# Normalising from the bank ahead of the second route, spatial queries split from the bank, and changed orders

### What is the reference?

```python
x = x + gnn(xn, ...) + performer(xn, ...)          # performer ends in "out @ Wo"
pooled = x.mean(axis=1)                            # x is layer-normalised ahead of the block
h = gelu(pooled @ router_w1.T + router_b1)
route = softmax(h @ router_w2.T + router_b2)
idx_s, idx_t = argmax(route[:, :4]), argmax(route[:, 4:])
xn = layernorm(x, norm_s); xt = layernorm(x, norm_t)
q, k, v = split(xn @ sp_in_w[idx_s].T + sp_in_b[idx_s]); q = q * 64 ** -0.5
# spatial attention, temporal attention with idx_t, cross attention, MLP
```

### What does the change do?

The graph's output is added to X tile by tile; X then enters the bank of `per_o` through a matmul with the identity, and the normalisation reads its statistics and its input from that bank, while ScalarE copies the bank to X later. The token sums come from matmuls with a column of ones. The variance of the normalised tile is computed from the first normalisation's variance and factor. The turned tiles of the block's input come ahead of the router's second product. The spatial query's high and low parts are taken from the bank with the bias alone, and the factor 0.125 goes into the weight and bias of the spatial keys. The weights `per_v` and `graph` change places, `per_o` is split earlier, and the roundings behind the attention heads, the work at the opening and two calls within attentions are put in other orders.

```diff
-WEIGHTS = (["mix_v", "mix_k", "mix_q", "gnn", "mix_p", "ffn_q", "ffn_k", "ffn_v", "ffn_o", "graph",
-            "per_v", "per_k", "per_q", "per_o", "sp_q", "sp_k", "sp_v", "tm_q", "tm_k", "tm_v",
+WEIGHTS = (["mix_v", "mix_k", "mix_q", "gnn", "mix_p", "ffn_q", "ffn_k", "ffn_v", "ffn_o", "per_v",
+            "graph", "per_k", "per_q", "per_o", "sp_q", "sp_k", "sp_v", "tm_q", "tm_k", "tm_v",
...
-        + both("per.kv", "g.out") + by_half("per.num") + both("per.oT", "per_o")
-        + both("r1.xT") + ["r1.hid", "r1.out"] + both("xT3", "sp_q", "sp_k") + ["sp_v.0"]
+        + both("per.kv", "g.out") + by_half("per.num") + ["per_o.0", "per.oT.0", "per_o.1", "per.oT.1"]
+        + ["r1.sum"] + both("xT3") + ["r1.hid", "r1.out"] + both("sp_q", "sp_k") + ["sp_v.0"]
...
-QUARTERS_BEHIND = [[0], [1], [2], [3], [4], [5], [], [6, 7]]
+QUARTERS_BEHIND = [[], [0], [], [1], [2], [3], [4], [5, 6, 7]]
...
-            keep_warm(14)
+            keep_warm(9)
...
-            heads_to_features("per")
-            for t in range(NT):
-                per_token("per_o", OT, t, "per.oT")
-
-
-            keep_warm(10)
-            turn_tile("r1.xT", XN, LN_X3, 0)
-            keep_warm(2)
-            turn_tile("r1.xT", XN, LN_X3, 1)
-            keep_warm(4)
+            pss = []
+            for t in range(NT):
+                pe.wait_ge(x_graph, t + 1)
+                pss.append(take(f"per_o.{t}"))
+                mm(pss[t][:, :], ident[:, :], X[:, t, :], start=True, stop=False)
+                turn_heads("per", t)
+            for t in range(NT):
+                high_out(pe, f"per.oT.{t}")
+                with_high(pss[t], "per_o", OT, t, begin=False)
+                stored(pe, f"per.oT.{t}")
+                with_low(pss[t], "per_o", OT, t)
+
+
+            keep_warm(8)
+            sums = take("r1.sum")
+            for t in range(NT):
+                pe.wait_ge(ln_out, 2 * LN_X3 + t + 1)
+                for c in range(DC):
+                    last = mm(sums[:, c:c + 1], XN[:, t, token(c)], V[:, 0, 0, P:P + 1], start=t == c == 0,
+                              stop=t == NT - 1, skip_group_check=True)
+                if t == 0:
+                    keep_warm(2)
+            last.then_inc(full_of("r1.sum"), 1)
+            turned = [take(f"xT3.{j}") for j in range(2)]
+            turn_chunks("xT3", turned, ZN, LN_Z, 0)
             router_hidden(1)
-            keep_warm(2)
+            turn_chunks("xT3", turned, ZN, LN_Z, 1)
             router_logits(1)
-            keep_warm(4)
-            two_chunks("xT3", ZN, LN_Z)
             keep_warm(8)
             routed_halves("sp_q", XT, lambda i: pe.wait_ge(split_high, 1 + i), lambda i: pe.wait_ge(split_low, 2 + i))
...
+                        if w == "sp_k":
+                            v.scalar_tensor_tensor(lo, raw(k), SCALE, hi.bitcast(F32), ALU.mult, ALU.subtract)\
+                                .then_inc(low_done[1], 1)
...
-                if n == 1:
-                    ln_apply(LN_Z, 1, XN, ZN)
+                behind_max()
...
+                    if p == HP:
+                        ahead_of_last()
...
-            filled(dve, "iota")
-            target_hots(0)
+            for t in range(NT):
+                dve.wait_ge(x_loaded[t], 16)
...
+            filled(dve, "iota")
+            target_hots(0)
...
-            for t in range(NT):
+            def add_graph(t):
+
                 stored(dve, f"g.out.{t}")
-                last = v.tensor_tensor(X[:, t, :], X[:, t, :], graph_out[:, t, :], ALU.add)
-            link(last)
-            linear_out("per")
+                v.tensor_tensor(X[:, t, :], X[:, t, :], graph_out[:, t, :], ALU.add).then_inc(x_graph, 1)
+
+            add_graph(0)
+            linear_out("per", 0)
...
                 turned_low("per.oT", OT, t)
             for t in range(NT):
-                add_to_x(f"per_o.{t}")
-                ln_stats(LN_X3, t, X)
-            for t in range(NT):
-                ln_apply(LN_X3, t, X, XN)
-
-
-            for t in range(NT):
-                job = f"r1.xT.{t}"
-                pool_tile(job).then_inc(read_of(job), 1)
-                stored(dve, job)
-            pooled()
-            for t in range(NT):
-                ln_stats(LN_Z, t, XN)
-            ln_apply(LN_Z, 0, XN, ZN)
-            route(1, K1, 2)
-
-
-            scale_shift("xT3.1", xsf, 1, "ns_w", "ns_b").then_inc(full_form, 1)
+                filled(dve, f"per_o.{t}")
+                ln_stats(LN_X3, t, bank(f"per_o.{t}")[:, :].unsqueeze(1).broadcast_to([P, NT, D]))
+
+            def normed_variance(t):
+
+                link(v.tensor_scalar(ve[:, t:t + 1], mv[:, t, 1:2], rstd[:, t:t + 1], rstd[:, t:t + 1], ALU.mult, ALU.mult))
+                v.tensor_scalar(ve[:, t:t + 1], ve[:, t:t + 1], EPS, None, ALU.add).then_inc(ln_var, 1)
+
+            for t in range(NT):
+                ln_apply(LN_X3, t, bank(f"per_o.{t}")[:, :].unsqueeze(1).broadcast_to([P, NT, D]), XN)
+                normed_variance(t)
+            for t in range(NT):
+                dve.wait_ge(ln_rstd, 2 * LN_Z + t + 1)
+                v.tensor_scalar(ZN[:, t, :], XN[:, t, :], rstd[:, t:t + 1], None, ALU.mult).then_inc(ln_out, 1)
+            route(1, K1, 2, lambda: scale_shift("xT3.1", xsf, 1, "ns_w", "ns_b").then_inc(full_form, 1))
+
+
...
-            for j in range(2):
-                scaled_query(f"sp_q.{j}", j, lambda c: scol[:, c:c + 1])
-            for j in range(2):
-                query_low("sp", j)
+            v.tensor_scalar(scol[:, DC:2 * DC], scol[:, DC:2 * DC], SCALE, None, ALU.mult).then_inc(key_bias, 1)
+            dve.wait_ge(key_bias, 1)
+            for j in range(2):
+                job = f"sp_q.{j}"
+                dve.wait_ge(q_high, 2 * SPLIT_SCORES.index("sp") + j + 1)
+                for f in range(2):
+                    c = 2 * j + f
+                    last = v.scalar_tensor_tensor(QR[1][:, c, :], bank(job)[:, f * N:(f + 1) * N], scol[:, c:c + 1],
+                                                  QR[0][:, c, :].bitcast(F32), ALU.add, ALU.subtract)
+                last.then_inc(read_of(job), 1)
...
+            attention("tm", lambda: value_row(1, "tm_v"), behind_probs=spatial_low)
...
+            for t in range(NT):
+                stored(dve, f"per_o.{t}")
...
-                s.copy(parts(k)[0], raw(k, choice)).then_inc(high_done, 1)
+                scale = SCALE if WEIGHTS[i] == "sp_k" else 1.0
+                s.activation(parts(k)[0], raw(k, choice), ACT.Copy, scale=scale).then_inc(high_done, 1)
...
+                    if name == "tm" and h == H - 1:
+                        spatial_high()
                     for n in QUARTERS_BEHIND[h]:
                         round_quarter(quarters[n])
-                if name == "tm":
-                    spatial_high()
...
                 for j in range(2):
+                    if bias:
+                        filled(act, f"{name}_q.{j}")
+                        shifted(f"{name}_q.{j}", QR[0], bias, j).then_inc(q_high, 1)
+                        continue
...
-            weight_high("graph")
+            weight_high("per_v")
             take_whole("ffn_v.0", V[:, 0, :, 0:P], by_pair)
-            attention("ffn", "per_v", "per_k")
+            attention("ffn", "graph", "per_k")
...
+            weight_high("per_o")
...
-            weight_high("per_o")
             turned_high("per.oT", OT)
+            for t in range(NT):
+                act.wait_ge(ln_out, 2 * LN_X3 + t + 1)
+                s.copy(X[:, t, :], bank(f"per_o.{t}")[:, :]).then_inc(read_of(f"per_o.{t}"), 1)
+            filled(act, "r1.sum")
+            s.copy(pool_c[:, :], bank("r1.sum")[:, 0:DC]).then_inc(read_of("r1.sum"), 1)
...
-                if j == 0:
-                    act.wait_ge(route_ready, 2)
-                    choice = s.value_load(ridx[0:1, 2:3], min_val=0, max_val=K1 - 1)
-                    weight_high("sp_q", range(2), choice)
-            weight_high("sp_q", range(2, DC), choice)
+            act.wait_ge(route_ready, 2)
+            weight_high("sp_q", choice=s.value_load(ridx[0:1, 2:3], min_val=0, max_val=K1 - 1))
             weight_high("sp_k")
...
-            query_high("sp")
+            act.wait_ge(scol_loaded, 16)
+            query_high("sp", lambda c: scol[:, c:c + 1])
             weight_high("tm_q")
-            act.wait_ge(scol_loaded, 16)
+            act.wait_ge(key_bias, 1)
             key_high("sp", lambda c: scol[:, DC + c:DC + c + 1])
...
-            source_hots(0, range(2))
+            source_hots(0, range(1))
...
             weight_low("mix_k")
-            source_hots(0, range(2, EG))
...
-            for w in ("ffn_v", "ffn_o", "graph", "per_v"):
+            for w in ("ffn_v", "ffn_o", "per_v", "graph"):
                 weight_low(w)
             rsqrt(LN_IN1)
-            for w in ("per_k", "per_q"):
+            for w in ("per_k", "per_q", "per_o"):
...
-            pool.wait_ge(phi_ready, 8)
-            weight_low("per_o")
```

(79 more changed lines are left out.)

### What does the profiler show before the change?

The page is one execution under the profiler, slowest core; times in us unless marked ns, Lnnn a source line. Parts: engine busy times, 40 slices in busy tenths (PEclk is TensorE's granted clock), DMA queues, the critical chain, the costliest instruction groups (busy, mean ns, idle before and its releaser), DMA issues. The chain is left out here.

```text
span 343.3 us, 6498 instructions
## 1 busy us (share of the span) xinstructions
PE 322.8 (94%) x2245; PEld 275.7 (80%) x2245; DVE 234.0 (68%) x429; ACT 194.5 (57%) x461; POOL 198.0 (58%) x172
## 2 busy tenths in 40 slices
PE   7999989899999999997989889999999998999996
PEld 7879867699666899975879668878799767899884
DVE  4999997649686604485799684255528788899700
ACT  3898869447992530454177992387436873475300
POOL 4898740146990660305256997299176981779900
PEclk9999999999999999999999999999999999999999
DMA  7970470049994170000039997035133551000000
GB/s 247 344 276 1 138 240 2 0 124 317 390 310 118 50 184 14 0 2 31 0 124 285 387 373 251 30 131 188 49 115 102 196 191 45 32 2 1 2 31 31
DMA packets 25842, 45.93 MB, mean 134 GB/s; under 512 B 3794, under 2 KB 3794, under 8 KB 25810
## 3 DMA queue, kind: packets, MB, share of 16 engines
q1 hardware_dynamic: 25522, 45.47, 39.8%
q10 hardware_dynamic: 288, 0.05, 0.1%
HBM read 44.99 MB, written 0.52 MB: 133 GB/s over the span
## 5 line engine op out<-in xcount | busy, mean ns | idle before, releaser
L2015 POOL TENSOR_TENSOR wl<-wraw,wh 128x512 fp32r<-128x512 f32 x123 | 167.5, 1361 | 53.9 <-ACT wh L1727 41.9
L1727 ACT CAST wh<-wraw 128x512 fp32r<-128x512 f32 (+1 forms) x136 | 78.1, 623 | 15.4 <-PE bank L568 4.7
L577 PE MATMUL bank<-XT,wh 128*128 128x256 f32 x208 | 51.4, 285 | 1.7 <-DVE Q L1369 0.7
L577 PE MATMUL bank<-XT,wl 128*128 128x256 f32 x208 | 50.9, 283 | 0.0
L577 PEld LDWEIGHTS bank<-XT,wh 128*128 128x128 f32 x208 | 39.8, 191 | 3.2 <-issue 1.4
L577 PEld LDWEIGHTS bank<-XT,wl 128*128 128x128 f32 x208 | 39.8, 191 | 0.0
L2005 POOL TENSOR_TENSOR rstd<-ve,half 128x1 f32<-128x1 f32 x14 | 8.5, 606 | 46.2 <-DVE ve L1158 43.7
L1786 ACT ACTIVATE PR<-bank,nmax 128x256 f32<-128x256 f32 (+1 forms) x64 | 29.2, 468 | 4.9 <-DVE nmax L1336 2.7
L584 PE MATMUL bank<-XT,wh 128*128 128x256 f32 x208 | 28.7, 283 | 0.0
L1345 DVE COPY PT<-bank 128x512 f32<-128x512 f32 (+1 forms) x32 | 19.7, 647 | 10.5 <-PE bank L862 10.5
L584 PEld LDWEIGHTS bank<-XT,wh 128*128 128x128 f32 x208 | 26.6, 192 | 0.0
(11 more groups left out here) (303 smaller groups left out, 715.8 us busy)
## 6 DMA issues: line engine op xcount, KB each, us to landing
wraw<-in_weights SPq DMA_DIRECT2D x88, 256.0 KB, 4.8
wraw<-in_sp_w SPq DMA_DIRECT2D x28, 256.0 KB, 5.1
wraw<-in_ffn_w SPq DMA_DIRECT2D x24, 256.0 KB, 6.2
wraw<-in_tm_w SPq DMA_DIRECT2D x16, 256.0 KB, 7.4
rslot<-in_rows SPq DMA_DIRECT2D x9, 256.0 KB, 5.0
X<-in_x SPq DMA_DIRECT2D x2, 256.0 KB, 3.2
router_w<-in_routers SPq DMA_DIRECT2D x1, 512.0 KB
out<-ZN SPq DMA_DIRECT2D x2, 256.0 KB, 2.0
```

The lines of the kernel that those rows point to most:

```text
L577: mm(ps[:, f * N:(f + 1) * N], part[:, token(2 * (j % 2) + f)], src[0][:, c, :], start=begin, stop=False, skip_group_check=True)
L1727: s.copy(parts(k)[0], raw(k, choice)).then_inc(high_done, 1)
L2015: g.tensor_tensor(lo, raw(k, choice), hi.bitcast(F32), ALU.subtract).then_inc(low_done[0], 1)
```

### What were the times without the change?

| what | value |
|---|---|
| median of 3 runs | 346.5 us |
| the profiled execution, its time | 345.06 us |
| the profiled execution, its span | 343.3 us |
| TensorE busy | 322.8 us (94%) |
| VectorE, ScalarE, GpSimd busy | 234.0, 194.5, 198.0 us |
| granted TensorE clock | 0.999 |
| VectorE busy tenths, the first eight of 40 slices of 8.58 us | 4 9 9 9 9 9 7 6 |
| low parts on GpSimd, L2015 | 123 x 1.361 us |
| roundings on ScalarE, L1727 | 136 x 0.623 us |
| TensorE's longest sum of waits by releaser | 2.8 us in 4 waits, for GpSimd's low parts |

### Faster or slower?

The edit saved 1.4% of the run time.

The kernel after took 341.6 us (median of 4, 341.37 to 343.33) against 346.99 us of the kernel before beside it: ratio 0.9857, 95% interval 0.9817 to 0.9897. A second measurement on another chip gave 341.78 against 345.89 us, ratio 0.9881 (0.9848 to 0.9915). The gain is thus 4.1 to 5.4 us by the medians. The profiled spans are 339.9 us after and 343.3 us before, so these two traces can account for 3.4 us of it.

What follows compares the result with a forecast made beforehand. It took the stretch from graph-and-performer output to spatial queries as bound by short steps across four engines ending in the second route. Terms 1 + 1 + 0.6 = 2.6 us, from 346.5 to about 343.8 us; 341.3 to 346.2 in 8 of 10 cases.

Steps and rivals of the forecast that it cites:

- terms of 1.6 us: Second route, put at 1 us, and the opening, put at 0.6 us.
- The roundings in the attentions: Shifted weight roundings in the four attentions: forecast at about zero.
- the case against: Attentions: three 0.62 us roundings behind the last head, heads 0.6 us later, identity passes paid in full: 347 us; slower 0.06.
- The output projection: Low parts come earlier and the 0.69 us residual addition moves to TensorE: net gain about 1 us.
- where half was counted: Output projection: two identity passes at 2 us, about half fitting where TensorE waits for VectorE.
- The route's own chain: Second route: one-column matmuls and a ScalarE copy replace turned tiles, reduction and sum; 1 us, loads earlier by as much.
- Moving 1.22 us of one-hot work at the opening: Second tile's normalisation comes 1.22 us earlier; half counted, 0.6 us, as VectorE is nearly full until about 50 us.
- the half that was counted: Opening: 0.6 us of the 1.22 us by which the second tile's normalisation comes earlier.
- The shorter split of the spatial queries: Spatial queries: about 3 us off VectorE, but the scores wait for keys, so no gain.

### Why was the prediction right on the direction and short on the size?

The main cause of the gain is not the shorter chain in front of the second route but three changes of order. With these three alone put into the kernel before, it took 342.83 us against 346.28 us, 3.45 us less, of the 4.1 to 5.4 us that the whole change gives. They are: roundings of weights moved away from between the exponentials, about 1.5 us by the traces (2.4 us in time when put back in the kernel after, 0.85 us alone in the kernel before); the projection's weight split earlier, 1.1 us by the traces; the temporal queries read ahead of the last probability copies, 0.9 us by the traces. The forecast was 343.8 us, within 341.3 to 346.2 (its terms sum to 2.6 us, which from 346.5 is 343.9); the time, 341.6 us, lies inside near the lower end, with 5.4 us gained where 3.2 us were forecast from 346.99. That it lies inside is in part luck: terms of 1.6 us that gave nothing to be seen in time stood against 2.4 us that the forecast left out.

- The roundings in the attentions were put at zero, and in the case against at a loss of 0.6 us behind each attention's last head. This is the step that failed. With the old order of the roundings put back alone, TensorE again waited 0.47 us ahead of scores and 0.45 us ahead of transposes for exponentials, the spatial attention grew from 17.21 to 18.23 us and the cross attention from 11.92 to 12.52. The loss behind the last head was 0.16 us in the cross attention. The page of before had a hint: copies that waited 10.5 us for transposes, and 1.4 us of transposes that waited for exponentials. The forecast read the change as a bill for the last head and did not ask what the roundings cost ahead of it.
- The output projection was put at 1 us and gave 1.1: from the performer's products to its end 11.06 us before, 9.97 after. The mechanism was only half right. With the addition on VectorE and the old chain to the route put back and the early split of its weight kept it took 9.93 us, so the low parts made earlier gave all of it. The two identity passes took 1.02 us each, as estimated, but nearly all of it fitted where half was counted: the stretch grew by 0.04 us net. Before, the transposes that now stand behind them waited 0.83 and 0.47 us for VectorE.
- The route's own chain was put at 1 us and gave 0.45 us from the performer's products to the indices (19.64 us with the old chain, 19.20 with the new one), and nothing that is seen in time: with the old chain put back the kernel took 341.15 us, against 341.6 and 341.78. Two things took the expected gain. From the second normalised tile to the router's first product it takes 1.76 us after and 1.80 before: the one-column sums take 0.95 us, and they start 0.48 us behind the tile, with four warming matmuls in front of them, where the transposes before started 0.05 us behind it. What the sums would give without these four was not tried. The normalisation from the bank is 0.80 instead of 0.55 us. Then ScalarE has its own chain behind the router's product: GELU, a table load of 1.28 us, the exponential. After the change the largest logit is there at 170.75 us and the exponential starts at 171.44, when the load ends, so turning tiles early cannot bring the indices nearer. The copies that ScalarE now makes ahead of the GELU also moved the GELU's own load of 1.28 us, from 158.28 us, where ScalarE was idle, to 168.57 us; it ends 0.18 us behind the router's first product. The Trainium skill, on the page "ScalarE: Activation LUTs" under "What ACT_TABLE_LOAD costs", puts a load at about 1283 ns and a whole switch at about 2.66 us with a drain. The trace agrees on the load, 1.28 us, but from the end of GELU (170.12) to the exponential it is 1.32 us in all, and the measurement decides.
- Moving 1.22 us of one-hot work at the opening behind VectorE's first normalisation was put at 0.6 us. It gave nothing that is seen in time: with the old opening put back the kernel took 340.89 us. The sums over edges start 0.8 us later there, and the first layer's products 0.16 us earlier, since TensorE waits for VectorE's copies at that point in either case (0.75 us with the old opening, 1.73 with the new one). Over all eleven traces the new opening is ahead by 1.5 us at the edge sums, 0.55 us at these products and 0.14 us at the performer's products. So the half that was counted did come as far as the products; what took the rest behind them stays open.
- The shorter split of the spatial queries was put at zero because the scores wait for the keys. The traces agree: added to the three changes of order, it leaves the stretch from the routed queries to the scores at 17.32 us against 17.28. It takes 1.6 us off VectorE there and not the 3 us forecast (1.26 + 1.66 instead of 1.65 + 2.83 us), and VectorE's wait for the keys grows from 2.16 to 3.23 us. Some tenths of a microsecond remain undecided in the times.
- The earlier reading of the temporal queries was not priced at all. Put behind the probabilities again, TensorE's wait of 0.70 us for their bank came back, and the stretch from the spatial spread of inverted sums to the temporal scores grew by 0.9 us, from 12.77 to 13.67.

What stays open is the exact sum. Between the two traces of before and after, the stretches from the performer's products to the end of the cross attention gain 4.1 us, and these products start 0.8 us later, which leaves the 3.3 to 3.4 us of the spans; the medians differ by 4.1 and 5.4 us. Two stretches in which weights are loaded by index vary by over 1 us from one execution to the next, with no link to any part of the change that the traces show.

### What carries over to other kernels?

Look at what stands between two steps of a short loop on an in-order engine, even when that engine is only 57% busy: a filler of 0.62 us between exponentials cost TensorE two waits of nearly half a microsecond in the spatial attention, and moving the same work cost 0.16 us behind the last head. A chain that is long in instructions gains little from steps taken off one engine when another has a step of fixed length in parallel, here a table load of 1.28 us. And before counting time for work moved out of the way, follow it to the next point where two engines meet: 0.9 us of the opening's early start was gone at the next wait for the same engine.

### What did the runs show of the hardware?

All five profiled executions with the new chain to the route show TensorE's granted clock at half of full, 1.2 of 2.4 GHz, around or behind the route. The six with the old chain show 1.00 there, from 164 to 184 us. In the kernel after, by its windows of TensorE (busy time, granted clock, share and rate of the loads):

```profile
168.00:170.00 2.00, 2.00 (x20) 1.00 0.00 0
170.00:172.00 2.00, 1.99 (x13) 0.69 0.00 0
172.00:174.00 2.00, 1.71 (x8) 0.50 0.00 0
```

What ran ahead of it were one-column sums, transposes and router products, and TensorE is recorded as busy for 2.00 of 2 us. Here the slow stretch fell on warming matmuls, 16 of which took 3.40 us instead of 1.95, and the indices came as in the others. In the second execution of the same kernel it fell on the routed queries, ahead of which TensorE had waited 2.47 us:

```profile
174.00:176.00 2.00, 2.00 (x11) 0.50 0.62 164
```

```profile
173.50 5.56 PE L646 MATMUL bank<-XT,wh 128*128 128x256 f32 x32 [2.47 <-ACT wh L1769]
```

Their first 32 took 5.56 instead of 4.06 us there. In the first execution they waited 0.77 us for the low parts of their weight, which hides a part of this; from the queries to the scores it was 17.72 against 16.98 us. That the lower clock made this difference is not shown, since two other executions took 17.58 and 17.62 us with the clock low ahead of the queries and full on them. A shortened chain thus can bring a lower clock along with it; what it costs to the end stays open.

VectorE's second copy of the inverted sums in the spatial attention (128x512) took 0.43 us in the five traces in which GpSimd made no low part of a weight at that time. In the six in which a low part was running when the copy started, it ended 0.28 to 0.29 us behind the end of that low part, and took 0.52 to 1.40 us. In five of these TensorE waited for it, 0.29 to 0.88 us. So it was with the three changes of order alone; GpSimd, VectorE, then TensorE:

```profile
210.39 1.27 POOL L2017 TENSOR_TENSOR wl<-wraw,wh 128x512 fp32r<-128x512 f32 x1
...
210.85 1.10 DVE L1323 COPY big<-rprob 128x512 f32<-128x512 f32 x1
...
212.00 0.66 PE L889 MATMUL bank<-ident,big 128*128 128x128 f32 x4 [0.57 <-DVE big L1323]
```
